# Attention and a mixture of experts in one kernel: five chunks instead of six, first tiles ahead of the last group's attention, combine loads spread

## The diff under test

Chunk 0 now has the first two groups, so that there are five chunks; the sizes needed by tiles 0, 17 and 33 stay the same. In a step, routing moves behind the normalised weights (`more(4)`), and each plan moves to an earlier step. What was ahead of tile 0 on TensorE, ScalarE and VectorE for the last group (weights, outputs, tanh, sum, statistics, gate, routing of the last two chunks) now stands among tiles 0 to 13; for six tiles `p_xT` and `p_Y` use one bank each. The combine loads of five groups, which were issued together ahead of tile 62's load, are issued one ahead of every second tile load from tile 64. There are 40 result buffers instead of 28.

```diff
-CHUNKS = ((0, 1), (1, 2), (2, 3), (3, 5), (5, 7), (7, 8))
+CHUNKS = ((0, 2), (2, 3), (3, 5), (5, 7), (7, 8))
-CA, CB = 2, 3
+CA, CB = 1, 2
-EARLY = 62
-UY = 28
+EARLY = 64
+UY = 40
+        RANKS = {4: 0, 5: 1, 7: 2}
+        LONE = 6
+        def p_xT(t):
+            return bank[2 if t < LONE or t % 2 == 0 else 5][:, 0:P]
+        def p_Y(t):
+            return bank[4 if t < LONE or t % 2 == 0 else 6][:, 0:P]
+        def freed(t):
+            return t if t < LONE else t if t == LONE else t - 1
@@ sync
                 if t == EARLY:
                     for a in range(UY):
-                        sp.wait_ge(s_yst[a], stored(T0, a))
-                    for g in range(GF):
-                        load_y(g)
+                        wait(sp, s_yst[a], stored(T0, a))
+                if t >= EARLY and t % 2 == 0:
+                    load_y((t - EARLY) // 2)
                 load_tile(t)
+            for g in range((T - EARLY + 1) // 2, GF):
+                load_y(g)
@@ gpsimd
             rstd2(3)
-            scatter(0, 3, 6)
+            scatter(0, 3, 5)
             rstd1(7)
-            scatter(0, 6, 8)
-            scatter(1, 0, 2)
+            scatter(0, 5, 9)
             rstd2(4)
-            scatter(1, 2, 7)
+            scatter(0, 9, 15)
             rstd2(5)
-            scatter(1, 7, 8)
-            scatter(2, 0, 5)
+            scatter(0, 15, 16)
+            scatter(1, 0, 5)
             rstd2(6)
-            scatter(2, 5, 8)
+            scatter(1, 5, 8)
             rstd2(7)
+            scatter(2, 0, 16)
             scatter(3, 0, 16)
-            scatter(4, 0, 16)
-            scatter(5, 0, 8)
+            scatter(4, 0, 8)
@@ scalar
-            evac(alT[:, :, :], p_alT[:, :], "Tal", "alc", NG - 1)
-            tanhs(NG - 1)
-            token_copy(NG - 2)
-            logit_copy(NG - 2)
...
                 if t == 0:
+                    evac(alT[:, :, :], p_alT[:, :], "Tal", "alc", NG - 1)
+                elif t == 1:
+                    tanhs(NG - 1)
+                    token_copy(NG - 2)
+                    logit_copy(NG - 2)
+                elif t == 4:
                     token_copy(NG - 1)
                     logit_copy(NG - 1)
@@ vector, in the steps
-                    if i == 2:
-                        if st in (4, 5, 6):
-                            place(st - 4)
-                            placed.append(st - 4)
-                        if st in (3, 4, 5, 7):
-                            route({3: 0, 4: 1, 5: 2, 7: 3}[st])
-                        if st == 6:
+                    if i == 2 and st == 6:
+                        spread(0, T1, 1)
+                    if i == 2 and st in RANKS:
+                        place(RANKS[st])
+                        placed.append(RANKS[st])
+                    if i == 4:
+                        if st + 1 in RANKS:
+                            route(RANKS[st + 1])
+                        if st == 5:
                             plan_a()
-                    if st == 6 and i == 4:
-                        run(table_ops(1))
-                    if st == 7 and i == 4:
-                        spread(0, T1, 1)
+                            run(table_ops(1))
+                    if i == 2 and st == NG - 1:
+                        dve.wait_ge(s_wi, 16 * WPC)
+                        copy_wi(0)
+                        copy_wi(1)
@@ vector, at the tiles
             norm2(NG - 2)
-            place(3)
-            placed.append(3)
-            add_x1(NG - 1)
-            stats2(NG - 1)
-            plan_b()
...
-            norm2(NG - 1)
-            route(4)
...
-            CB_FROM = 60
+            CB_FROM = 61
...
+                if u == 1:
+                    add_x1(NG - 1)
+                    stats2(NG - 1)
+                elif u == 2:
+                    route(3, 0, 6)
+                elif u == 3:
+                    norm2(NG - 1)
+                    route(3, 6, 12)
+                elif u == 4:
+                    plan_b()
+                elif u == 5:
+                    place(3)
+                    placed.append(3)
+                    route(4, 0, 6)
+                elif u == 6:
+                    route(4, 6, 12)
+                elif u == 7:
                     place(4)
                     placed.append(4)
...
+                elif u == 8:
                     plan_end()
...
+                elif u in (9, 10, 11):
+                    run(table[4 * (u - 9):4 * (u - 8)])
+                elif u == 13:
                     spread(T1, T, 2)
@@ tensor
-            weights(NG - 1)
-            rank(3)
-            outputs(NG - 1)
-            gate_tokens(NG - 2)
-            gate(NG - 2)
-            gated[0] = NG - 1
...
                 if u == 0:
+                    weights(NG - 1)
+                elif u == 1:
+                    outputs(NG - 1)
+                    gate_tokens(NG - 2)
+                    gate(NG - 2)
+                    gated[0] = NG - 1
+                elif u == 3:
+                    pe.wait_ge(q["alc"], NG)
+                    pe.wait_ge(q["x1"], NG)
+                elif u == 4:
                     gate_tokens(NG - 1)
                     gate(NG - 1)
                     gated[0] = NG
+                    rank(3)
+                elif u == 6:
                     rank(4)
```

More of the change, by code:

```diff
@@ L79, in build @@
         p_tid, p_eid = bank[3][:, 256:256 + T], bank[3][:, 384:384 + T]
-        p_H, p_xT, p_Y = [bank[0], bank[1]], [bank[2], bank[5]], [bank[4], bank[6]]
+        p_H = [bank[0], bank[1]]
         ident = sb("ident", [P, P])
@@ L468, in step @@
                     tanhs(g1)
+                if ok2:
+                    token_copy(g2)
                 if okf:
@@ L471, in step @@
                 if ok2:
-                    token_copy(g2)
+                    logit_copy(g2)
                 if okf:
@@ L479, in step @@
                 if okn:
[L480 to L484, removed]
+                    norm1(gn, 1, GB)
             evac(encT[:, :, :], p_encT[:, :], "Tenc", "encc", 0)
@@ L501, in copy_x @@
                 act.wait_ge(t_xT, t + 1)
-                sc.activation(xT[t % 2][:, :], p_xT[t % 2][:, 0:P], ACT.Copy).then_inc(t_xc, 1)
+                sc.activation(xT[t % 2][:, :], p_xT(t), ACT.Copy).then_inc(t_xc, 1)
             def gelus(t):
@@ L527, in _ @@
                 if t == 0:
+                    evac(alT[:, :, :], p_alT[:, :], "Tal", "alc", NG - 1)
[4 more added lines that the diff above has]
+                elif t == 4:
                     token_copy(NG - 1)
                     logit_copy(NG - 1)
-                if t == T1:
+                elif t == T1:
                     act.wait_ge(s_md, NC)
@@ L745, in at, with copy_wi @@
                 def at(i):
-                    if i == 2:
-                        if st in (4, 5, 6):
-                            place(st - 4)
-                            placed.append(st - 4)
-                        if st in (3, 4, 5, 7):
-                            route({3: 0, 4: 1, 5: 2, 7: 3}[st])
-                        if st == 6:
-                            plan_a()
-                    if st == 6 and i == 4:
-                        run(table_ops(1))
-                    if st == 7 and i == 4:
-                        spread(0, T1, 1)
-                return at
+                    if i == 2 and st == 6:
[7 more added lines that the diff above has]
+                        if st == 5:
+                            plan_a()
+                            run(table_ops(1))
[3 more added lines that the diff above has]
+                        copy_wi(1)
+                return at
+            expert = [dve.alloc_register(f"expert{i}") for i in range(NX)]
+            def copy_wi(t):
+                dve.reg_load(expert[t % NX], eidi[0:1, t:t + 1])
+                ev = dve.snap(expert[t % NX], min_val=0, max_val=E - 1)
+                wait(dve, t_up, t - 2)
+                v.tensor_copy(wi_t[t % 3][:, :], wi[:, bass.ds(ev * M, M)]).then_inc(t_wi, 1)
             stats1(0)
@@ L766, in _ @@
                 step(st, more(st))
[L768 to L774, removed]
             def add_bias(t):
@@ L778, in add_bias @@
                 dve.wait_ge(t_down, t + 1)
-                v.tensor_tensor(ys[t % UY][:, :], p_Y[t % 2][:, 0:P], boutb[:, bass.ds(ev * P, P)], ALU.add).then_inc(t_y, 1)
+                v.tensor_tensor(ys[t % UY][:, :], p_Y(t), boutb[:, bass.ds(ev * P, P)], ALU.add).then_inc(t_y, 1)
             def find_rows(t):
@@ L808, in _ @@
             norm2(NG - 2)
-            place(3)
-            placed.append(3)
-            add_x1(NG - 1)
-            stats2(NG - 1)
-            plan_b()
-            dve.wait_ge(s_wi, 16 * WPC)
-            copy_wi(0)
-            copy_wi(1)
-            norm2(NG - 1)
-            route(4)
             dve.wait_ge(s_bout, 16)
             table = list(table_ops(4))
-            CB_FROM = 60
+            CB_FROM = 61
             done = 0
@@ L832, in _ @@
                     find_rows(u)
```

(40 more changed lines are left out.)

## The program it belongs to

```python
def reference(x, ctx, pt, lens, W_a, W_c, W_gate, W_in, b_in, W_out, b_out):   # x, ctx: 32 x 128 x 128
    q = layernorm(x)
    score = einsum('nqh,hk,nlk->nql', q, W_a, ctx)
    score = where(outside pt +- 16 or past lens, -1e9, score)
    align = softmax(score, axis=2) * exp(-(idx - pt)**2 / 128)[:, None, :]
    context = einsum('nql,nlh->nqh', align, ctx)
    x = x + tanh(concatenate([context, q], axis=2) @ W_c.T)
    z = layernorm(x)
    top_w, top_idx = top_k(z @ W_gate, 2)                     # 8 experts, 2 for each token
    combine = one_hot(top_idx) weighted by softmax(top_w)
    for e in range(8):
        y = gelu(z @ W_in[e] + b_in[e]) @ W_out[e] + b_out[e]  # 128 -> 512 -> 128
        x = x + combine[..., e, None] * y
    return x
```

## Where the time went without the edit

| stretch (us) | PE | DVE | ACT | POOL | PEclk | DMA |
|---|---|---|---|---|---|---|
| 40 to 60, steps | 16.66 | 18.09 | 12.21 | 8.05 | 0.83 | 0.63 |
| 60 to 80, steps with routing | 15.82 | 18.25 | 11.18 | 14.41 | 1.00 | 0.47 |
| 80 to 100, last step, tile 0 | 10.67 | 14.81 | 6.71 | 13.79 | 0.65 | 0.15 |
| 100 to 110, first tiles | 8.73 | 7.37 | 5.21 | 7.56 | 0.84 | 0.50 |
| 150 to 200, tiles | 50.00 | 24.30 | 34.91 | 38.11 (40 stores) | 1.00 | 0.32 |
| 200 to 235, combine loads begin | 30.58 | 15.99 | 19.12 | 21.74 | 0.90 | 0.41 |
| 250 to 274, tail | 0.00 | 8.94 | 2.08 | 3.50 | 0.57 | 0.47 |

### Its profile

One profiled execution on the slowest core, in us unless ns is written; L12 is line 12 of the kernel. 1 busy time (PEld: TensorE's weight loads), 2 busy tenths in 40 slices (PEclk: granted clock), 3 DMA queues, 4 the chain that ended last, 5 costly groups with the idle time before them and its releaser, 6 DMA issues.

```text
span 273.4 us, 7185 instructions
## 1 busy us (share of the span) xinstructions
PE 216.6 (79%) x1735; PEld 204.1 (75%) x1735; DVE 167.5 (61%) x681; ACT 154.4 (56%) x530; POOL 157.5 (58%) x185
## 2 busy tenths in 40 slices
PE   6678997987773868999999999999999939993000
PEld 4367886876663747899999999999999939993000
DVE  3366999898999586775545445454554524778260
ACT  2489995483742245556676676766767623661110
POOL 6111322558757567777777777777777762545020
PEclk9999998699995759999999999999999977999555
DMA  5364784854601135243432333233221790114670
GB/s 170 112 194 91 217 231 150 248 144 132 174 30 51 42 88 132 82 129 109 115 92 73 102 95 94 79 97 88 84 70 50 229 325 22 36 35 117 199 223 0
DMA packets 38024, 32.47 MB, mean 119 GB/s; under 512 B 4753, under 2 KB 32723, under 8 KB 37984
## 3 DMA queue, kind: packets, MB, share of 16 engines
q1 hardware_dynamic: 33664, 23.48, 31.7%
q0 software_dynamic: 4320, 8.53, 9.1%
HBM read 20.74 MB, written 11.70 MB: 119 GB/s over the span
## 4 chain that ended last, share of the span: by engine, by line
PE 50%; DVE 16%; POOL 9%; DMA 8%; issue 6%; ACT 4%; SPq 4%; DVEq 0%; ACTq 0%; POOLq 0%
PE bank L1033 22%; PE bank L1021 22%; POOL slots L367 5%; POOL rs L351 4%; DMA xin<-slots 3%; PE bank L1014 3%; DVE st L566 2%; DVE al L620 2%; DVE xs L791 2%; DMA eout<-ys,dst 2%; DVE rows L592 2%; DMA yb<-eout 1%; DMA bin_r<-in_b_in 1%; SPq L290 1%; DVE mv L570 1%
## 5 line engine op out<-in xcount | busy, mean ns | idle before, releaser
L512 ACT ACTIVATE hid<-bank,binT 128x128 f32<-128x128 f32 x284 | 81.4, 369 | 48.7 <-PE bank L1021 48.7
L374 POOL DMA_INDIRECT eout<-ys,dst x71 | 70.2, 989 | 32.3 <-DVE ys L779 16.8
L1033 PE MATMUL bank<-wo,hid 128*128 x568 | 76.8, 280 | 0.9 <-DVE ys L779 0.8
L1021 PE MATMUL bank<-xT,wi_t 128*128 128x128 f32 x568 | 76.9, 279 | 0.0
L367 POOL DMA_INDIRECT slots<-rows,slot x64 | 62.9, 983 | 18.8 <-issue 17.6
L1033 PEld LDWEIGHTS bank<-wo,hid 128*128 128x128 f32 x568 | 70.4, 195 | 1.8 <-issue 1.6
L1021 PEld LDWEIGHTS bank<-xT,wi_t 128*128 128x128 f32 x568 | 70.8, 196 | 0.2 <-issue 0.2
L779 DVE TENSOR_TENSOR ys<-bank,boutb 128x128 f32<-128x128 f32 x71 | 20.7, 291 | 45.8 <-PE bank L1033 44.6
L774 DVE COPY wi_t<-wi 128x512 f32 x71 | 31.8, 448 | 20.9 <-issue 16.7
L351 POOL TENSOR_TENSOR rs<-ve,mhalf 128x4 f32<-128x4 f32 x16 | 18.6, 1164 | 44.3 <-DVE ve L573 44.3
L1014 PE MATMUL bank<-ident,xin 128*128 128x128 f32 x71 | 20.2, 285 | 6.9 <-DMA xin<-slots 6.9
(11 more groups left out here) (137 smaller groups left out, 258.5 us busy)
## 6 DMA issues: line engine op xcount, KB each, us to landing
xin<-slots SPq DMA_DIRECT2D x71, 66.0 KB, 1.9
yb<-eout SPq DMA_DIRECT2D x8, 512.0 KB, 5.7
xs<-in_x SPq DMA_DIRECT2D x8, 256.0 KB, 4.4
enc<-in_ctx SPq DMA_DIRECT2D x8, 256.0 KB, 4.7
gs<-gauss_d SPq DMA_DIRECT2D x8, 256.0 KB, 4.7
wi<-in_w_in SPq DMA_DIRECT2D x4, 512.0 KB, 6.5
wo<-in_w_out SPq DMA_DIRECT2D x4, 512.0 KB, 7.5
eout<-ys,dst POOLq DMA_INDIRECT x71, 2.3
```

The source lines that it names most:

```text
L374: g.indirect_dma_start(eout, bass.IndirectOffsetOnAxis(ap=dst[a][:, :], axis=0), ys[a][:, :], None, bounds_check=NROWS - 1, oob_is_err=Fal ...
L512: ins = sc.activation(hid[t % 3][:, c, :], p_H[t % 2][:, c * P:(c + 1) * P], ACT.Gelu, bias=binT[:, bass.ds(ev * MC + c, 1)])
L1021: ins = mm(p_H[t % 2][:, c * P:(c + 1) * P], wi_t[t % 3][:, c * P:(c + 1) * P], xT[t % 2][:, :], start=True, stop=True)
L1033: ins = mm(p_Y[t % 2][:, 0:P], hid[t % 3][:, c, :], wo[:, bass.ds(ev * M + c * P, P)], start=c == 0, stop=c == MC - 1)
```

## On the chip

Run time went up by 2.8%.

The changed kernel takes 283.07 us (median of four runs, 282.04 to 283.2) against 275.9 before: ratio 1.0279, 95% interval 1.0232 to 1.0326. It is slower by 2.8%. The profiled execution took 283.09 us, with a span of 281.0 us instead of 273.4.

A forecast was written before the change was run, and what follows sets the result against it. The prediction took GpSimd's scatters and stores, not TensorE, to bound the changed kernel: 275.9 us, plus 11 for the later last root, minus 12 of GpSimd slack, about 275 us, range 270 to 280.

The forecast's parts named there:

- TensorE alone would finish 3 to 5 us earlier: Expert tiles on TensorE: earlier tile 0 and single combine loads were to end its work some 3 to 5 us earlier.
- tile 0 comes 1.5 us sooner: Start of the expert tiles: one routing chain less ahead was to move tile 0 from 99.55 to perhaps 98.
- the last root comes 11 us later: GpSimd: the last group's second reciprocal root, ahead of 40 scatters, was to start at about 108 instead of 96.81.
- GpSimd's slack of 12: GpSimd's stores: the last could have started at 237 but started at 249.25, so about 12 us were spare.
- GpSimd sets the end: Second half: with its slack used up, GpSimd, not TensorE, was to set the end, the last store starting near 248.
- The tail behind the last store: The kernel's end, after the last store's start: it was to stay unchanged.
- spread combine loads save 4.4 us: Later tile loads: single combine loads between them were to save the 4.4 us TensorE lost to the burst.
- The slower case that the prediction named: First tiles at low clock, VectorE behind, root 5 us later, combines awaiting loads: 280 us; slower by over 1% given 0.26.

## Looking back

### Why the prediction was wrong

It foresaw 275 us and no clear difference; the kernel takes 283.07. The main cause of the loss is that the last group's attention, gate and routing were moved from in front of the expert tiles, where they filled TensorE's wait for tile 0's rows, to between the first tiles, where the tiles wait for them. With that work put back ahead of tile 0, and the two banks per tile buffer that go with it, the kernel took 272.39 us, 10.7 less, and 1% less than the kernel before. The order of the work alone makes 7.8 of these 10.7 us, the banks the rest. The stretch from tile 0 to tile 13 fell from 41.9 to 32.6 us by it.

- **The step that failed: that TensorE alone would finish 3 to 5 us earlier, although the moved work now stands among the first tiles.** The forecast had an earlier start of 1.5 us and 4.4 us of saved waiting, so that it left only 1 to 3 us for the moved work, and summed neither its products nor its waits. TensorE's time from tile 0 to tile 13 went from 30.2 to 41.9 us; some 2.5 of this can be a lower clock in one execution, since the kernel before with nothing but its combine loads changed took 32.8 for the same stretch. Set against the kernel with the work put back, 9.3 us are the change's: 4.4 of additional products on TensorE, which was busy for 35.1 us instead of 30.7, and 4.9 of waits, with 6.9 us idle instead of 1.9. The waits in the timeline between the tiles are these: 0.74 and 1.44 for ScalarE's copies ahead of the gates, 0.82 for the bias of a tile that stood behind routing on VectorE, 0.33 and 2.77 ahead of the ranks, 0.76 ahead of the tile table. While TensorE stands at such a wait, the tile's own products behind it stand too. The Trainium skill, "PSUM — Partial Sum Buffer", section "Engine vs sequencer instructions", says that matmuls start and complete in program order and that the queues of ScalarE, VectorE and GpSimd are strict first-in first-out; the trace agrees, with 2.77 us in which TensorE stood ahead of a rank while the next down product stood behind it.

- **What the moved work had cost before: nearly nothing.** Tile 0 cannot start before the first three groups are scattered and their rows loaded. The chain that ended last shows this in the kernel before, ahead of the up product at 99.55:

```profile
93.31 2.27 DMA slots<-rows,slot
...
97.19 1.84 DMA xin<-slots
```

  In the changed kernel TensorE waited 12.9 us for that load; with the work put back in front it waited 3. Counted from the first group's normalised weights, tile 0 then started 82.9 us later instead of 82.5, so the work in front cost its start 0.5 us at most. The prediction gave the moved work no price at its old place, and so did not see that there was nothing to gain.

- **That tile 0 comes 1.5 us sooner, with one routing chain less.** It came 3.5 us later. 1.3 us of that were there at the first group's normalised weights (20.50 us instead of 19.22), and are no effect of the change: the traces of all the kernels, with the same code up to there, spread from 18.1 to 21.1. From there to the last group's weights the steps took 68.6 us instead of 66.6. The other kernels with the new order in the steps gave 69.0 to 69.7 here, the other one with the old order 66.8, so the new order costs the steps about 2 to 3 us. Which of its moves does was not tried. The kernel with the chunks and the step order alone took 275.32 us, the same as before: by its trace the late start was swallowed by the standstill near tile 61.

- **That the last root comes 11 us later, GpSimd's slack of 12 is used up, and GpSimd sets the end.** The root came 15.3 us later, so the mechanism was right and the size low. But GpSimd did not set the end: with its wait filled by eleven scatters its stores began 8.9 us sooner, and the kernel took 282.94 us. At 1.28 us a store, the 70 stores after the first, which started at 164.74, would have let the last start at 254.3; it started at 258.57. So GpSimd still had some 4 us of slack behind the late TensorE. The slack of 12 was read with two slips that cancel: the row at 249.25 is the last store but one, and a store takes 1.28 us rather than 1.25. The last store, at 250.54, could have started at 238.9, 11.6 us sooner. The tail behind the last store was unchanged, as forecast: 22.9 us before, 22.4 after.

- **That spread combine loads save 4.4 us.** They work, and were sized as a constant where they are not. In the kernel before the standstill cost TensorE 7.2 us: 5.7 at tile 61, of which 4.4 are the wait for the load, and 1.5 at the tile behind it, with a granted clock of 0.50 from 224 to 229. In the kernel with the new chunks and step order it cost 0.4 in the one execution traced, and exchanging the loads was worth 2.9 us by the medians (272.39 to 275.32). In the traces of these two kernels the stores release the burst at the same time, and TensorE meets less of a standstill where it is 4.2 us later.

- **Not in the sum: one bank each for the input transpose and the down product in six tiles.** Put back into the 272.39 us kernel, it cost 2.9 us by the medians and 2.1 by the stretch from tile 0 to tile 13. How much of it the changed kernel pays, where TensorE's waits show 1.3 us for these buffers, stays open.

The slower case that the prediction named, at 280 us and with the root 5 us later still, came true in its conditions more than in its path. The granted clock was 0.67 from 100 to 110, and the root came 4 us behind the 108 foreseen. But the end followed TensorE's tiles and not the root, and no combine load held TensorE: it has no wait from 150 on.

The two profiled executions add up: 1.3 us at the first group, 2.2 more to tile 0, 11.7 more to tile 13, 7.2 less to the last store and 0.4 less in the tail make 7.6, a span of 281.0 against 273.4. By the medians, one kernel after the other: chunks and step order 0.25 us (no clear difference), spread loads -2.9, single banks +2.9, work among the tiles +7.8. That these come to +8.0, from 275.07 to 283.07, shows nothing by itself, since each is the difference to the one before it; against the kernel before that was measured beside it, at 275.9, the changed kernel lost 7.2. The work among the tiles, split by the kernel with the attention put back ahead and the routing left late (275.8 us), is 3.4 for the routing and, if the parts simply add, 4.4 for the attention. By the stretch from tile 0 to tile 13 it is 2.0 and 5.3, so the split is rough.

### What to carry to other kernels

Before work is moved out of the way of a start, read what the start waits for: if it is a transfer that the work doesn't delay, the work was nearly free there (0.5 us here), and between the iterations of a saturated loop it is not (9.3 us here, with the single banks). Sum the first iterations of the loop engine by engine in program order, waits included, instead of giving the moved work a share of "slack". A standstill that is released by another engine's progress is not a constant to be saved; here it shrank when the waiting engine was late anyway.

### What the hardware showed that was not expected

The two single buffers, which showed as 1.3 us of waits in the changed kernel, showed as 2.4 us of waits for the down product's copy instead of 0.7 in the kernel where little else stood in the way, and cost 2.1 us there from tile 0 to tile 13: a wait's row tells what ended last, not what would come next.

The lower of the two clock levels, 1.2 instead of 2.4 GHz, came back among the first tiles. In the changed kernel the granted clock was 1.00 from 112 to 118, 0.72 from 118 to 124, where TensorE had stood 1.44 us, 1.00 again from 124 to 130, and 0.57 from 130 to 134, after it had stood 2.77 us. The four products of an up product, 1.06 us at the full clock, took 1.75 there. A wait alone doesn't decide it: with the attention put back in front and the routing left late, TensorE stood the same 1.44 us ahead of the same gate, and the clock stayed at 1.00 from 112 to 121. What does decide it, these runs don't show.
